# Seven graph layers on one core: transposes of the next layer moved into the aggregation, with weight sums and waits reordered

## The diff under test

- In the second relational layer the first eight tiles are transposed between the tiles of the first layer's aggregation (tile t-2 behind aggregation tile t), the last two behind it, and all ten copies are made before the layer's products begin. The wait on `gate_out` is gone from `transpose_tile`.
- TensorE waits for that layer's root and gate weights behind the aggregation instead of ahead of it; VectorE does so behind the sums.
- Two products with the root weights (tiles 0 and 1) run before the wait for `w2_ready`.
- The last 22 sums of half bases stand in front of the epilogues that they stood behind.
- In the two convolutions and the three mean layers, the transposes of tiles 0 and 1 run in the aggregation of the layer ahead, behind its tiles 6 and 8; ScalarE makes the copies at tiles 8 and 9 of its own loop.

```diff
@@ transpose_tile
                 if g >= 2:
                     pe.wait_ge(hT_ready, g - 1)
-                if l == RGCN1 and t >= 2:
-                    pe.wait_ge(gate_out, g - 1)
@@ TensorE
             rest_products(RGCN0)
+            for t in range(NT):
+                aggregate_tile(RGCN0, t)
+                if t >= 2:
+                    transpose_tile(RGCN1, t - 2)
+
             pe.wait_ge(weights_in, 16 * loads_before(CONV0))
-            for t in range(NT):
-                aggregate_tile(RGCN0, t)
-
-            transpose_tile(RGCN1, 0)
+            for n in range(2):
+                pe.wait_ge(hT_ready, NT + n + 1)
+                self_product(RGCN1, n)
+                transpose_tile(RGCN1, NT - 2 + n)
             pe.wait_ge(w2_ready, 1)
-            for t in range(NT):
-                if t + 1 < NT:
-                    transpose_tile(RGCN1, t + 1)
-                pe.wait_ge(hT_ready, NT + t + 1)
+            pe.wait_ge(hT_ready, 2 * NT)
+            for t in range(NT):
                 gate_product(RGCN1, t)
                 z_product(RGCN1, t, 0)
                 z_product(RGCN1, t, 1)
-                self_product(RGCN1, t)
+                if t >= 2:
+                    self_product(RGCN1, t)
             pe.wait_ge(split_done, splits_before(CONV0))
             rest_products(RGCN1)
+
+            def transpose_ahead(l, t):
+
+                if t in (6, 8):
+                    transpose_tile(l, (t - 6) // 2)
+
             for t in range(NT):
                 aggregate_tile(RGCN1, t)
+                transpose_ahead(CONV0, t)
@@ TensorE, layers from CONV0 on
                 pe.wait_ge(weights_in, 16 * loads_before(l + 1))
-                transpose_tile(l, 0)
                 for t in range(NT):
-                    if t + 1 < NT:
+                    if 1 <= t < NT - 1:
                         transpose_tile(l, t + 1)
...
                     aggregate_tile(l, t)
+                    if l != SAGE2:
+                        transpose_ahead(l + 1, t)
@@ ScalarE
             for t in range(2, NT):
                 widen(t)
-            copy_hT(RGCN1, 0)
-            for t in range(NT):
-                if t + 1 < NT:
-                    copy_hT(RGCN1, t + 1)
+                if t >= 4:
+                    copy_hT(RGCN1, t - 4)
+            for t in range(NT - 4, NT):
+                copy_hT(RGCN1, t)
+            for t in range(NT):
                 open_gates(RGCN1, t)
...
                 std(t)
+                if t >= NT - 2:
+                    copy_hT(CONV0, t - NT + 2)
             for l in LAYERS[2:]:
-                copy_hT(l, 0)
                 for t in range(NT):
-                    if t + 1 < NT:
+                    if 1 <= t < NT - 1:
                         copy_hT(l, t + 1)
                     high_part(l, t)
-                if l == CONV1:
+                if l != SAGE2:
                     for t in range(NT):
-                        std(NT + t)
+                        if l == CONV1:
+                            std(NT + t)
+                        if t >= NT - 2:
+                            copy_hT(l + 1, t - NT + 2)
@@ VectorE
             add_rests(RGCN0)
-            dve.wait_ge(weights_in, 16 * loads_before(CONV0))
             late = NBAS - SUMS_PAIRED
             for t in range(NT):
-                epilogue(RGCN0, t)
                 for n in range(SUMS_PAIRED + late * t // NT, SUMS_PAIRED + late * (t + 1) // NT):
                     sum_basis2(n)
+                epilogue(RGCN0, t)
             dve.wait_ge(basis2_used, NBAS)
             dve.engine_nop().then_inc(w2_ready, 1)
+            dve.wait_ge(weights_in, 16 * loads_before(CONV0))
+            for n in range(2):
+                self_term(RGCN1, n)
             for t in range(NT):
                 low_part(RGCN1, t, 0)
                 low_part(RGCN1, t, 1)
-                self_term(RGCN1, t)
+                if t >= 2:
+                    self_term(RGCN1, t)
```

More of the change, by code:

```diff
@@ L905, in _ @@
             rest_products(RGCN0)
-            pe.wait_ge(weights_in, 16 * loads_before(CONV0))
             for t in range(NT):
                 aggregate_tile(RGCN0, t)
-            transpose_tile(RGCN1, 0)
+                if t >= 2:
+                    transpose_tile(RGCN1, t - 2)
+            pe.wait_ge(weights_in, 16 * loads_before(CONV0))
+            for n in range(2):
+                pe.wait_ge(hT_ready, NT + n + 1)
+                self_product(RGCN1, n)
+                transpose_tile(RGCN1, NT - 2 + n)
             pe.wait_ge(w2_ready, 1)
+            pe.wait_ge(hT_ready, 2 * NT)
             for t in range(NT):
-                if t + 1 < NT:
-                    transpose_tile(RGCN1, t + 1)
-                pe.wait_ge(hT_ready, NT + t + 1)
                 gate_product(RGCN1, t)
```

## What the kernel has to compute

```python
def rgcn_gate_layer(x, row, col, edge_type, basis, att, gate_w, root, bias):
    w = jnp.einsum('rb,bio->rio', att, basis)
    x_j = x[col]
    ...
        gate = jax.nn.sigmoid(x_j @ gate_w[r, :, 0])
        msgs.append(gate[:, None] * x_j @ w[r])
    msg = jnp.where((edge_type == 0)[:, None], msgs[0], msgs[1])
    agg = jax.ops.segment_sum(msg, row, num_segments=x.shape[0])
    return agg + x @ root + bias
...
h = jax.nn.relu(rgcn_gate_layer(x, row, col, edge_type, basis1, att1, gate_w1, root1, bias1))
out = rgcn_gate_layer(h, row, col, edge_type, basis2, att2, gate_w2, root2, bias2)
...
# graph convolution
self_term = diag[:, None] * (x @ W0)
msgs = edge_vals[:, None] * (x @ W1)[edge_src]
h = relu(self_term + jax.ops.segment_sum(msgs, edge_dst, num_segments=n) + b)
...
# mean aggregation
neigh = jax.ops.segment_sum(h[src], dst, num_segments=n) * inv_deg
h = h @ Ws_self[l] + neigh @ Ws_neigh[l] + bs[l]
```

## Baseline

| what | before |
|---|---|
| time, median of 3 | 1664.16 us (1663.18 to 1666.76) |
| the profiled execution: its time, its span | 1655.82 us, 1654.1 us |
| TensorE busy with matmuls | 1492.4 us (90%) |
| VectorE busy | 792.5 us (48%) |
| ScalarE busy | 410.2 us (25%) |
| mean granted clock of TensorE | 0.966 |
| TensorE in the chain that ended last | 65% |

### Profiler output for the unedited kernel

How to read it: one execution, slowest core, us unless ns; L and a number is a source line. 1 busy time by engine, 2 the same in 40 slices (tenths; PEclk the granted TensorE clock), 3 DMA queues, 4 the chain that set the end, 5 groups by cost and what they waited for, 6 DMA issues and landing times.

```text
span 1654.1 us, 14461 instructions
## 1 busy us (share of the span) xinstructions
PE 1492.4 (90%) x5692; PEld 881.6 (53%) x5692; DVE 792.5 (48%) x1139; ACT 410.2 (25%) x612; POOL 311.4 (19%) x308
## 2 busy tenths in 40 slices
PE   4898999786998999999999999999999999995676
PEld 2334555454774547854444444447547447555665
DVE  6564899793672112432111244222212115578997
ACT  1122333232212112311001100110110113239985
POOL 2488888820000001100100021000000001100000
PEclk9999999998998999999999999999999999898998
DMA  9798443433330004253300043701001012200111
GB/s 226 254 323 251 101 115 85 105 115 95 123 119 13 0 1 123 78 127 68 96 0 0 0 138 93 164 3 56 0 20 39 1 32 78 84 20 0 48 47 32
DMA packets 56806, 135.46 MB, mean 82 GB/s; under 512 B 17832, under 2 KB 29434, under 8 KB 56093
## 3 DMA queue, kind: packets, MB, share of 16 engines
q1 hardware_dynamic: 23654, 74.63, 15.1%
q0 software_dynamic: 18800, 47.76, 11.2%
q10 hardware_dynamic: 14270, 11.94, 2.7%
HBM read 108.05 MB, written 22.92 MB: 79 GB/s over the span
## 4 chain that ended last, share of the span: by engine, by line
PE 65%; POOL 14%; DVE 6%; issue 6%; ACT 4%; DMA 3%; SPq 0%; POOLq 0%; DVEq 0%; ACTq 0%
PE ps L778 31%; POOL edge_table L631 14%; PE ps L842 11%; PE ps L835 10%; PE ps L848 8%; DMA arena<-in_L_gnn_basis 2%; PE ps L772 2%; DVE arena L1708 1%; ACT arena L1246 1%; ACT arena L1247 1%; ACT arena L1253 1%; PE ps L1026 1%; DVE arena L1342 1%; DVE arena L1696 1%; PE ps L974 1%
## 5 line engine op out<-in xcount | busy, mean ns | idle before, releaser
L778 PE MATMUL ps<-arena 128*125 128x512 f32 x1360 | 617.8, 605 | 6.3 <-ACT arena L1106 6.3
L778 PEld LDWEIGHTS ps<-arena 128*125 128x125 f32 x1360 | 251.8, 192 | 293.7 <-issue 286.3
L631 POOL DMA_INDIRECT edge_table<-arena x160 | 229.4, 1433 | 93.3 <-issue 93.3
L842 PE MATMUL ps<-z_rel,wide 125*125 125x512 f32 x800 | 188.5, 398 | 16.2 <-issue 16.2
L842 PEld LDWEIGHTS ps<-z_rel,wide 125*125 125x125 f32 x800 | 149.7, 187 | 55.8 <-issue 18.3
L835 PE MATMUL ps<-arena 125*125 125x512 f32 x400 | 172.0, 592 | 0.0
L1026 PE MATMUL ps<-arena 125*125 125x129 f32 x800 | 107.2, 295 | 51.6 <-DVE arena L1708 48.6
L848 PE MATMUL ps<-z_sage,counts 125*125 125x512 f32 x600 | 144.0, 400 | 4.2 <-issue 4.2
L749 PE MATMUL ps<-arena 128*128 128x512 f32 x240 | 117.4, 635 | 31.3 <-DMA arena<-in_L_gnn_basis 30.9
L1342 DVE SCALAR_TENSOR_TENSOR arena<-arena,att 128x1024 f32<-128x1024 f32 x116 | 142.7, 1278 | 5.9 <-DMA arena<-in_L_gnn_basis 5.6
L1106 ACT ACTIVATE arena<-ps 128x500 f32<-128x500 f32 x80 | 46.3, 586 | 370.3 <-PE ps L772 370.3
(11 more groups left out here) (190 smaller groups left out, 1369.5 us busy)
## 6 DMA issues: line engine op xcount, KB each, us to landing
arena<-in_L_gnn_basis SPq DMA_DIRECT2D x120, 512.0 KB, 5.2
x_resid<-arena POOLq DMA_DIRECT2D x30, 250.0 KB, 2.7
adj_weight<-arena ACTq DMA_DIRECT2D x50, 122.1 KB
counts<-adj_count POOLq DMA_DIRECT2D x1, 6103.5 KB, 34.6
arena<-adj_weight SPq DMA_DIRECT2D x2, 2929.7 KB
arena<-x_resid POOLq DMA_DIRECT2D x20, 250.0 KB, 3.2
arena<-in_L_gnn_W POOLq DMA_DIRECT2D x4, 1024.0 KB, 6.7
arena<-in_L_gnn_Ws_neigh POOLq DMA_DIRECT2D x3, 1024.0 KB, 6.9
```

Of the source, the lines that this page charges most:

```text
L631: pool.indirect_dma_start(table_d, bass.IndirectOffsetOnAxis(slot[:, c:c + 1], 0), rec[:, c, :], None, bounds_check=last_slot, oob_is_err= ...
L778: last = pe.matmul(bank, lhsT=hT_tile(g)[:, k, :], rhs=w(k), start=(k == 0), stop=(k == KT - 1))
L842: last = pe.matmul(bank, lhsT=wide[0:P, g % 2, k, r, :], rhs=z_rel[0:P, k, r, s, :], start=(k == 0 and r == 0 and s == 0), stop=(k == NT - ...
```

## Timing with the edit

The kernel now needs 1.2% less time.

| what | before | after |
|---|---|---|
| time, median of the runs taken together | 1665.46 us (1663.18 to 1667.7) | 1643.49 us (1642.84 to 1647.87) |
| ratio | | 0.9875 (0.9856 to 0.9894) |
| the profiled execution: its time, its span | 1655.82 us, 1654.1 us | 1643.59 us, 1641.8 us |
| TensorE busy with matmuls | 1492.4 us | 1487.3 us |
| VectorE busy | 792.5 us | 792.3 us |

The kernel became faster by 1665.46 - 1643.49 = 22 us between the medians, and by 1665.46 x (1 - 0.9875) = 20.8 us by the ratio, whose interval is 17.6 to 24.0 us. The two profiled spans differ by only 12.3 us.

A forecast was written before the change was run, and what follows sets the result against it. TensorE was taken to set the time, so its idle stretches between phases counted. Gains of 4 (weight wait) + 9 (summed weights) + 4 (clock) + 5 + 1 (boundaries) - 1 (breaking in) = 22 us gave 1642 us, range 1634 to 1650.

The forecast's parts named there:

- the wait for the summed weights: Behind the first aggregation: TensorE's 9.16 us wait, with the sums ahead of the epilogues, was to lose some 9 us.
- the clock behind it: First products after the wait for the summed weights: a shorter gap should give back some 2 us of slow start.
- the weight wait ahead of the first aggregation: TensorE's idle stretch of 13.16 us, held by gate weights: aggregation to start 4 us earlier (0 to 7).
- a sooner return of the clock: First aggregation's matmuls: a shorter idle stretch ahead should give back some 2 us of TensorE's slow start.
- the branch over the blocks for unusual graphs: Ahead of the first aggregation: its share of the 4 us between weight landing and first matmul was left untold.
- The layer boundaries: Between phases: perhaps 5 of 7 us go where a norm ends the block, 1 us together at the other three.
- breaking into the aggregation: Transposes moved into the aggregations, not removed: may cost 1 us.
- The feared way to be slower: Sums ahead of epilogues wait for transfers, holding up ten aggregation tiles 4 us each: about 1682 us; slower: chance 0.03.

## Afterwards

### Why the prediction was right in its sum and wrong in one of its terms

**The forecast time held**: 1642 us were forecast and 1643.49 measured. The 22 us of gain were the sum of several terms; one of them came to nothing, the largest came out as forecast, and the rest was somewhat too small.

**The main cause is the wait for the summed weights of the second relational layer.** Before, TensorE stood idle for 9.16 us until VectorE had finished the last sums, and then began the products at a granted clock of 0.62 over the first 6.1 us. The stretch from the first aggregation matmul to the end of the second layer's products took 223.39 us; with the change it takes 212.21, so 11.2 us went there. The forecast had 9 us for the wait and 2 for the clock behind it: 11. Two parts of the change do the same work here. With the sums put back behind the epilogues alone the stretch is 213.27 us, with the two root products put back alone 214.25, and with both put back 223.54: the whole gain of the stretch is lost again, and the kernel takes 1653.37 us instead of 1643.49 (0.994 of the time before instead of 0.9875). Either part hides nearly the whole wait, the order of the sums by having the weights ready when the aggregation ends, the root products by giving TensorE 7.2 us of matmuls meanwhile. The forecast credited the sums and let the root products cover the last epilogue only; that was one of two sufficient reasons.

**The term that failed is the weight wait ahead of the first aggregation**, forecast at 4 us (0 to 7), with about 2 more for a sooner return of the clock. The forecast took TensorE's 13.16 us of idleness to be held by the gate weights, because the chain named them, and left open how much of the last 4 us was the branch over the blocks for unusual graphs. With the wait moved away TensorE idled 12.74 us, and with the wait alone put back 13.27; from the last self term to the first matmul it took 7.60 and 7.96 us. So the move of the wait gained 0.4 us at most. What held was that branch. With the two blocks taken out of TensorE's program the first matmul came 1.12 us after the last self term instead of 7.60. During those 7.60 us the profile shows two transfers of 16 KB on the queue that it calls "instruction", which end 1.58 us ahead of the first matmul; with the blocks out there are none. Before the change the gate weights had landed 4.2 us before TensorE went on, so the wait had already been met. The sign was a line of 4.21 us behind the landing that the chain calls "issue", time in which the engine waits for nothing that the profile shows: where the last sum was all that TensorE waited for, in the kernel with both parts put back, it went on 0.11 us behind it.

The Trainium skill, "Runtime: NRT & Kernel Launch", section "Instruction fetch mechanics", says that a taken branch to a target outside the instructions held on chip forces a fetch of the target before execution goes on. The trace agrees: 6.5 us of idleness went with the branches, and the two transfers with them. The four later aggregations that a branch of this kind precedes (those of the second relational and the three mean layers) all begin with a stop of 1.3 to 5.2 us in every trace, and TensorE goes on 1.4 to 1.7 us behind the end of such a transfer; the two of the convolutions, which have no such branch, begin without one. That the transfer is what holds TensorE is concluded from these times; it was not delayed by itself.

**The clock came back at one place and not at the other.** The forecast gave each of the two places some 2 us for it, from a shorter gap. At the first the idle stretch hardly changed and TensorE's first 4.13 us of matmuls ran at a granted clock of 0.50, as before. Even with the gap cut to 6.08 us the clock was 0.50 for the first 3.97 us and 0.73 for the next 4. Behind the aggregation, where the two root products kept TensorE at work, it stayed at 1.00 (2.4 GHz); with both parts put back it was 0.54 there for 6.3 us. Two short pauses of 0.6 and 0.7 us with light work between them (a transpose and eight products of two columns), as with the root products put back, were already followed by 6.1 us at 0.72, which cost 1.7 us on the first tile's products (12.24 us instead of 10.54).

**The layer boundaries gave what was forecast for them, and the blocks behind gave more.** At the two boundaries where a layer norm ends the block, 5 of 7 us were forecast, 1 us at the other three, and 1 us was taken off for breaking into the aggregation. Before, TensorE waited 2.40 and 3.12 us for ScalarE's first copies at the two norms and 6.3 us at all five boundaries; with the change it waits for none of them. Each transposed tile costs 0.43 us of TensorE within the aggregation, as it did between the products, so breaking in cost nothing more. From the end of the second layer's products to the end of the last mean layer's products the stretch fell from 736.88 to 729.07 us, 7.8 us, where 5 had been forecast (5 + 1 - 1). Of the 1.5 us beyond the waits, 0.95 is a stop in the middle of the second relational layer's aggregation, 0.43 us with the change and 1.38 before, which nothing in the forecast stood for.

**The sum**: 11.2 + 7.8 = 19.0 us by the traces and 20.8 by the timed runs (17.6 to 24.0), against 11 + 5 + 6 = 22 forecast. The 6 us of the first aggregation were never there; the blocks behind made up for 2.8 of it. The remaining 1.8 us between trace and timed runs lie within the interval. That the total still came within 1.5 us of the forecast is in that part luck.

**The feared way to be slower did not occur.** The sums ahead of the epilogues did wait for transfers, 0.82 us before the last one, but the last sum still ended as the aggregation did, and no aggregation tile was held up: from the fourth on each took 9.30 to 9.32 us plus 0.43 for a transpose.

### What to carry to other kernels

When the chain names a transfer and an "issue" of some microseconds follows its landing, the wait was met already: look for what the engine itself was doing, here skipping program blocks that are never entered; the profile's transfers of instructions tell when it gets what lies behind them. Where two remedies cover the same wait, undo each alone and then both; here undoing each alone cost 1 to 2 us and undoing both 11. Here it was better to fill a wait with full products than to shorten it: behind two pauses of 0.6 and 0.7 us the clock was already lower, and the first products paid 1.7 us for it.

### What the runs showed of the hardware that was not expected

- Skipping two program blocks that are not entered cost TensorE 6.5 us (7.60 us with them, 1.12 without). Two 16 KB transfers of instructions ended 1.58 us ahead of its first matmul behind them.
- Taking them out won those 6.5 us at the first aggregation and cost 6.4 us in the second mean layer, where TensorE stopped 3.69 us in the middle of matmuls that wait for nothing and ran at a granted clock of 0.70 for 9.69 us behind it. A 16 KB transfer of instructions lies in the stop, at a time when loads of weights take 97.3% of the DMA engines, and TensorE goes on 1.47 us behind its end. The edit shifts where TensorE's instructions lie; that this is the reason was not tried. The Trainium skill, "Runtime: NRT & Kernel Launch", section "Instruction fetch mechanics", says that crossing a block of instructions is mostly hidden. The trace agrees for most: of the 33 such transfers between the first aggregation's start and that of the last mean layer in the kernel with the change, four are followed by a stop of over 1 us, each where TensorE skips a block. That the stop of 3.69 us is such a crossing is likely from the transfer in it, but no run shows it; if it is, it was not hidden.
- Ahead of the last mean layer's aggregation TensorE stood 5.20 us with the change, and at most 1.5 us ahead of any mean layer's aggregation with only the weight wait put back, a kernel with the same instructions in nearly the same places. A 16 KB transfer of instructions from 1345.93 to 1346.96 us lies in the stop of 5.20 us, and TensorE goes on 1.39 us behind it. With the sums put back behind the epilogues the stop is 4.93 us and has such a transfer too. Why TensorE waits for this transfer in some kernels and not in others stays open.
- The granted clock after 6.08 us of idleness came back later than after 12.74 us: 0.73 against 0.98 in the second 4 us of matmuls.
